# Three-layer macaron transformer: loads reordered, statistics split, small tasks moved between engines, a newly planned order

### What is the reference?

```python
x = x + 0.5 * ffn_block(layernorm(x))      # layer 0
x = x + alibi_attention(layernorm(x))      # layer 1: 16 heads of 8, softmax over all 1024 keys, @ Wo
x = x + 0.5 * ffn_block(layernorm(x))      # layer 2, the same weights as layer 0

def ffn_block(u):
    h = rms(u, n1_w)
    q, k, v = rms(heads(h @ wq.T), qn_w), rms(heads(h @ wk.T), kn_w), heads(h @ wv.T)
    ao = softmax(causal(q @ k.T / sqrt(8))) @ v @ wo.T ; ao[..., :32] = 0
    x1 = u + ao
    y = rms(x1, n2_w)
    w = top2_of_4(softmax(y @ gate_w.T))
    moe = w0*gelu(y@e0_up)@e0_down + w1*(silu(y@e1_w1)*(y@e1_w2))@e1_down \
        + w2*gelu(gelu(gelu(y@l1)@l2)@l3)@l4 + w3*gelu(gelu(y@e3_down)@e3_up)@e3_out
    moe[..., :32] = 0
    return x1 + moe
```

### Which lines change?

- The weights come in five transfers instead of two. The three parts for experts and output (`w_up`, `w_mid`, `w_down`), the constant rows of the second buffer (`keys1*`, `rows1*`) and the weights of layer 1's attention are issued only after the stack of the second chunk's keys; each waits in the planner for the one before. Steps wait for the part that they read.
- `p_stats` on GpSimd makes only the factor of the norm; a new step `p_rstd` makes the second factor, which `m_u` reads.
- `m_u` (the centred and scaled tokens, kept for the residual) goes from VectorE to GpSimd.
- The copy of the transposed maxima out of PSUM (`turn`) goes from VectorE to ScalarE.
- ScalarE starts with a small square root.
- The planner: new urgencies, both costs of a change (`RELUCTANCE`, `CUT_RELUCTANCE`) are 0, DMA transfers follow each other instead of each having a fixed landing time, other estimates of durations. As the durations of table and cut changes are added only where that cost is above 0, the planner now adds none. So every engine's order is new.

```diff
+WEIGHTS = {"w_early": ("wq", "gate"), "w_up": ("gate", "wo"), "w_mid": ("wo", "d0"), "w_down": ("d0", "aq"), "w_attn": ("aq", None)}
+LATE = ["w_up", "w_mid", "w_down"] + [f"{k}1{e}" for k in ("keys", "rows") for e in range(2)] + ["w_attn"]
 LOADS = ["x0", "vectors", "w_early", "heads"] + [f"x{c}" for c in range(1, len(PREP[0]))] + \
-        [f"{k}{par}{e}" for par in range(2) for k in ("keys", "rows") for e in range(2)] + ["w_late"]
-
-URGENCY = {'m_up': 58.5,
...
+def weight_load(part):
+
+    return next(n for n in WEIGHTS if weight_columns(n).start <= WAT[part] < weight_columns(n).stop)
...
-URGENCY = {'m_up': 58.5,
-           'm_ao': 70.2,
-           'm_down': 22.2,
-           'm_gate': 307.8,
...
+URGENCY = {'p_rstd': 60.2,
+           'm_up': -4.7,
+           'm_ao': 40.2,
+           'm_down': 107.1,
...
-RELUCTANCE = 3.0
+RELUCTANCE = 0
...
-CUT_RELUCTANCE = 1.0
-DMA_US = 2.2
-LANDING = {("load", "x0"): 3.5, ("load", "x1"): 4.0, ("load", "x2"): 6.0, ("load", "w_early"): 5.0, ("load", "heads"): 3.0,
-           ("load", "keys00"): 7.0, ("load", "keys01"): 7.0, ("load", "rows00"): 7.0, ("load", "rows01"): 7.0,
-           ("load", "keys10"): 9.0, ("load", "keys11"): 9.0, ("load", "rows10"): 9.0, ("load", "rows11"): 9.0,
-           ("load", "w_late"): 17.0, ("p_store",): 2.2, ("stack",): 4.6, ("rows2",): 5.0}
+CUT_RELUCTANCE = 0
+
+TRANSFER = {("load", "x0"): 0.8, ("load", "x1"): 0.8, ("load", "x2"): 1.5, ("load", "vectors"): 0.1, ("load", "heads"): 0.1,
+            ("load", "w_early"): 1.4, ("load", "w_up"): 2.5, ("load", "w_mid"): 2.8, ("load", "w_down"): 2.2, ("load", "w_attn"): 1.3,
+            ("load",): 1.7, ("p_store",): 0.8, ("stack",): 2.6, ("turn",): 0.3, ("rows2",): 3.4, ("m_x",): 0.5}
+LANDING_US = 1.7
...
     for name in LOADS:
-        step(("load", name), ("d", ISSUE_US, []))
+        after = []
+        if name in LATE:
+            at = LATE.index(name)
+            after = [("d", ("load", LATE[at - 1]) if at else ("stack", 0, 1, 1))]
+        step(("load", name), ("d", ISSUE_US, after))
...
-             ("v", 0.07 + 0.07 * na, [two and ("d", ("turn",) + two)]),
+             ("s", 0.07 + 0.11 * na, [two and ("d", ("turn",) + two)]),
...
+            ends = now + more + length(op)
+            if e == "d":
+                moving = max(moving, free_at[e]) + transfer(op[1])
+                ends = moving + LANDING_US
...
+                def wait_weights(part):
+
+                    load = weight_load(part)
+                    if load in ("w_early", "w_up"):
+                        pe_waits.wait_ge({"w_early": "v_early", "w_up": "v_late"}[load], sm, 1)
+                    else:
+                        pe_waits.wait_ge("d_" + load, sm, 16)
...
+                act_waits.wait_ge("v_ones", sm, 1)
+                act.activation(ROOT[:, 0:1], CMP[:, 0, 0, 0:1], ACT.Sqrt)
...
+                    elif s[0] == "turn":
+                        _, l, u, g = s
+                        i, n = NTH_UNIT[l, u, g], UNITS[l][u][1] * P
+                        if i >= 2:
+                            act_waits.wait_ge(f"d_max{i % 2}", sm, turned[SEQ[i - 2]])
+                        act_waits.wait_ge("t_ring", sm, nth["t", s])
+                        rows = len(max_rows(l, u)) * 4 * NC_ROWS
+                        act.activation(CTS[0:rows, i % 2, 0:n], ring_bank(s).bitcast(BF16)[0:rows, 0:n], ACT.Copy).then_inc(sm["s_turn"], 1)
...
-                    elif s[0] == "turn":
-                        _, l, u, g = s
-                        i, n = NTH_UNIT[l, u, g], UNITS[l][u][1] * P
-                        if i >= 2:
-                            dve_waits.wait_ge(f"d_max{i % 2}", sm, turned[SEQ[i - 2]])
-                        dve_waits.wait_ge("t_ring", sm, nth["t", s])
-                        rows = len(max_rows(l, u)) * 4 * NC_ROWS
-                        dve.tensor_copy(CTS[0:rows, i % 2, 0:n], ring_bank(s).bitcast(BF16)[0:rows, 0:n]).then_inc(sm["v_ring"], 1)
...
-                    elif s[0] == "m_u":
-                        _, l, c = s
-                        lo, n = DONE[l][c]
-                        old = former(EXPERT_CHUNKS, (l, c))
-                        if old:
-                            dve_waits.wait_ge("v_x", sm, nth["v", ("m_x",) + old])
-                        dve_waits.wait_ge("g_stats", sm, latest("g", [("p_stats", l, k) for k in
-                                                                chunks_over(l, (position(l, lo), position(l, n)))]))
-                        for t in range(n):
-                            at = position(l, lo + t)
-                            last = dve.tensor_scalar(UM[:, t, :], tile(at), MV[:, at, 0:1], RSTD[:, at:at + 1],
-                                                     ALU.subtract, ALU.mult)
...
                         if is_ffn(l):
-                            pool.tensor_scalar(RR[:, at], MV[:, at, 1], 1.0 + RMS_EPS, RMS_EPS * LN_EPS, ALU.mult, ALU.add)
+                            link(pool.tensor_scalar(RR[:, at], MV[:, at, 1], 1.0 + RMS_EPS, RMS_EPS * LN_EPS, ALU.mult, ALU.add))
                         else:
-                            pool.tensor_scalar(RR[:, at], MV[:, at, 1], LN_EPS, None, ALU.add)
+                            link(pool.tensor_scalar(RR[:, at], MV[:, at, 1], LN_EPS, None, ALU.add))
+                        pool.tensor_tensor(RR[:, at], RR[:, at], minus_half(n), ALU.pow).then_inc(sm["g_stats"], 1)
+                    elif s[0] == "p_rstd":
+
+                        _, l, c = s
+                        lo, n = PREP[l][c]
+                        at = slice(lo, lo + n)
+                        pool_waits.wait_ge("v_stats", sm, nth["v", ("p_stats", l, c)])
                         link(pool.tensor_scalar(RSTD[:, at], MV[:, at, 1], LN_EPS, None, ALU.add))
-                        pool.tensor_tensor(RR[:, at], RR[:, at], minus_half(n), ALU.pow)
-                        pool.tensor_tensor(RSTD[:, at], RSTD[:, at], minus_half(n), ALU.pow).then_inc(sm["g_stats"], 1)
+                        pool.tensor_tensor(RSTD[:, at], RSTD[:, at], minus_half(n), ALU.pow).then_inc(sm["g_rstd"], 1)
+                    elif s[0] == "m_u":
+                        _, l, c = s
+                        lo, n = DONE[l][c]
+                        old = former(EXPERT_CHUNKS, (l, c))
+                        if old:
+                            pool_waits.wait_ge("v_x", sm, nth["v", ("m_x",) + old])
+                        pool_waits.wait_ge("g_rstd", sm, latest("g", [("p_rstd", l, k) for k in
+                                                                chunks_over(l, (position(l, lo), position(l, n)))]))
+                        for t in range(n):
+                            at = position(l, lo + t)
+                            last = pool.tensor_scalar(UM[:, t, :], tile(at), MV[:, at, 0:1], RSTD[:, at:at + 1],
+                                                      ALU.subtract, ALU.mult)
+                        last.then_inc(sm["g_u"], 1)
                     elif s[0] == "p_square":
                         _, l, c, w = s
                         n = made(l, c, w)[1] * P
@@ -1519,8 +1569,7 @@
...
-                        sp.wait_ge(sm["v_ring"], nth["v", s])
+                        sp.wait_ge(sm["s_turn"], nth["s", s])
...
```

More of the change, by code:

```diff
@@ L280 @@
-URGENCY = {'m_up': 58.5,
-           'm_ao': 70.2,
-           'm_down': 22.2,
-           'm_gate': 307.8,
[L284 to L318, removed]
+        [f"{k}0{e}" for k in ("keys", "rows") for e in range(2)] + LATE
@@ new lines, in weight_columns @@
+def weight_columns(name):
+    first, end = WEIGHTS[name]
+    return slice(WAT[first], WAT[end] if end else WCOLS)
+def weight_load(part):
[4 more added lines that the diff above has]
+           'm_down': 107.1,
+           'm_gate': 305.0,
+           'ones': 14.5,
+           'p_split': -211.4,
+           'p_store': -265.7,
+           'm_square': 22.5,
+           'm_rexp': -13.7,
+           'values': -389.3,
+           'evac': 188.3,
+           'm_u': -266.9,
+           'p_sum': 63.8,
+           'm_route': 63.2,
+           'max': -2.5,
+           'p_stats': -194.0,
+           'score': 1.7,
+           'm_out': -89.7,
+           'p_qk': 420.2,
+           'split': 135.8,
+           'turn': 121.3,
+           'stack': -285.3,
+           'p_norm': -57.5,
+           'p_spread': 209.6,
+           'p_root': -174.3,
+           'out': 55.8,
+           'm_norm': 411.2,
+           'p_turn': -141.5,
+           'm_x': -385.9,
+           'm_yturn': -245.4,
+           'load': -240.4,
+           'p_square': 385.9,
+           'm_logits': 6.6,
+           'm_rms': 57.4,
+           'diag': -4.5,
+           'm_aturn': 183.8,
+           'p_v': 351.9,
+           'rescale': 13.1,
+           'rows2': -106.1}
@@ L334 @@
+TRANSFER = {("load", "x0"): 0.8, ("load", "x1"): 0.8, ("load", "x2"): 1.5, ("load", "vectors"): 0.1, ("load", "heads"): 0.1,
```

(90 more changed lines are left out.)

### What did one profiled run look like?

How to read it: one execution, slowest core, us unless ns; L and a number is a source line. 1 busy time by engine, 2 the same in 40 slices (tenths; PEclk the granted TensorE clock), 3 DMA queues, 4 the chain that set the end, 5 groups by cost and what they waited for, 6 DMA issues and landing times.

```text
span 575.7 us, 11945 instructions; the slowest of 8 cores (569.4 to 575.7 us)
## 1 busy us (share of the span) xinstructions
PE 489.0 (85%) x4808; PEld 238.0 (41%) x4808; DVE 406.1 (71%) x748; ACT 370.4 (64%) x513; POOL 140.2 (24%) x381
## 2 busy tenths in 40 slices
PE   3667989999898999988787888989899987998965
PEld 2544357346433733552122222342234444564544
DVE  4227895976878687687679879886895738578114
ACT  2415468688677676468565676659778793756832
POOL 6235331351233033203010100040311253312110
PEclk9557899999999999699989989998899998899979
DMA  8964710022050003303200000000700033000000
GB/s 148 247 137 113 126 18 2 1 65 50 2 112 3 1 3 66 82 2 83 29 1 2 3 2 0 3 3 2 159 10 2 19 69 71 15 2 13 3 1 9
DMA packets 37232, 24.21 MB, mean 42 GB/s; under 512 B 5832, under 2 KB 35768, under 8 KB 37048
## 3 DMA queue, kind: packets, MB, share of 16 engines
q1 hardware_dynamic: 37176, 23.44, 19.7%
HBM read 14.10 MB, written 8.91 MB: 40 GB/s over the span
## 4 chain that ended last, share of the span: by engine, by line
PE 54%; DVE 21%; ACT 12%; issue 5%; POOL 3%; DMA 3%; SPq 1%; POOLq 0%; DVEq 0%; ACTq 0%
PE PS L914 16%; DVE NM L1168 15%; PE PS L893 9%; ACT EXPS L1045 8%; PE PS L1015 8%; PE PS L865 8%; PE PS L840 4%; PE PS L1024 3%; DMA scratch_parts<-PARTS 2%; PE PS L937 1%; DVE WS L1385 1%; PE PS L957 1%; PE PS L881 1%; DMA KS<-scratch_parts 1%; DVE WD L1381 1%
## 5 line engine op out<-in xcount | busy, mean ns | idle before, releaser
L1168 DVE TENSOR_REDUCE NM<-PS 128x2 f32<-128x1024 f32 (+1 forms) x248 | 293.2, 1215 | 60.5 <-PE PS L872 31.2
L1045 ACT ACTIVATE EXPS<-PS 128x1024 f32<-128x1024 f32 (+1 forms) x280 | 247.6, 933 | 90.6 <-PE PS L893 88.4
L914 PE MATMUL PS<-EXPS,V 128*32 128x256 f32 (+2 forms) x1984 | 161.3, 403 | 3.0 <-ACT EXPS L1045 2.0
L893 PE MATMUL PS<-QS,KS 64*128 64x256 bf16 (+2 forms) x992 | 104.0, 283 | 28.4 <-DVE NM L1168 16.1
L865 PE MATMUL PS<-KS,QS 64*128 64x512 bf16 (+1 forms) x544 | 100.9, 389 | 18.5 <-ACT EXPS L1045 5.9
L893 PEld LDWEIGHTS PS<-QS,KS 64*128 64x128 bf16 x992 | 32.5, 95 | 118.1 <-issue 38.4
L1455 POOL CAST CT<-NM 128x8 bf16<-128x8 f32 (+2 forms) x44 | 8.8, 200 | 249.4 <-DVE NM L1182 131.9
L914 PEld LDWEIGHTS PS<-EXPS,V 128*32 128x32 f32 x1984 | 41.7, 110 | 51.9 <-issue 35.5
L865 PEld LDWEIGHTS PS<-KS,QS 64*128 64x128 bf16 x544 | 26.2, 97 | 73.1 <-issue 24.4
L1015 PE MATMUL PS<-HID,W 128*128 128x256 f32 x228 | 55.5, 400 | 0.8 <-ACT HID L1133 0.7
L1015 PEld LDWEIGHTS PS<-HID,W 128*128 128x128 f32 x228 | 44.7, 201 | 8.9 <-ACT HID L1133 2.3
(11 more groups left out here) (121 smaller groups left out, 454.5 us busy)
## 6 DMA issues: line engine op xcount, KB each, us to landing
KS<-scratch_parts SPq DMA_DIRECT2D x16, 192.0 KB, 4.6
scratch_parts<-PARTS SPq DMA_DIRECT2D x15, 192.0 KB, 2.5
QS<-scratch_parts SPq DMA_DIRECT2D x14, 192.0 KB, 4.4
scratch_parts<-PARTS SPq DMA_DIRECT2D x18, 128.0 KB, 2.0
W<-weights SPq DMA_DIRECT2D x1, 2050.0 KB, 16.8
QS<-query_rows SPq DMA_DIRECT2D x6, 256.0 KB, 9.6
KS<-scratch_parts SPq DMA_DIRECT2D x4, 384.0 KB, 6.1
scratch_parts<-PARTS SPq DMA_DIRECT2D x3, 384.0 KB, 2.8
```

The source lines that it names most:

```text
L893: last = pe.matmul(ring_bank(s, BANK, e)[:, i * n * P:(i + 1) * n * P], KS[at, par, 2 * g + q, kt * P:(kt + 1) * P], QS[at, par, 2 * g + q ...
L914: last = pe.matmul(to[32 * j:32 * j + 32, (lo - a0) * P:na * P], V[:, l % 2, kt, VW * h:VW * h + 32], exps(l, u, g, kt)[:, j, :], start=(k ...
L1045: act.activation(planes, both_banks(of, many * w).rearrange("p e (q n) -> p e q n", q=many), ACT.Exp)\
L1168: dve.tensor_reduce(least, both_banks(of, many * n).rearrange("p e (q n) -> p e q n", q=many), AXX, ALU.max, negate=True).then_inc(sm["v_r ...
```

### How long did it take before?

| what | before |
|---|---|
| median of 3 runs | 577.75 us |
| lowest / highest | 575.19 / 611.86 us |
| profiled execution, its own time | 577.47 us |
| span of the profiled execution, slowest core | 575.7 us |
| PE busy | 489.0 us (85%) |
| DVE busy | 406.1 us (71%) |
| ACT busy | 370.4 us (64%) |
| POOL busy | 140.2 us (24%) |
| DMA | 24.21 MB, mean 42 GB/s |

### What was expected?

TensorE, busy 85%, was taken to bound most of the span, with DMA bounding the start. 577.7 us less 8 for the start and 1 for the rest gave about 568.5; predicted 568 us, range 557 to 580.

### Did it help?

The edit cost 5.1% of the run time.

The changed kernel takes 606.06 us (median of 4 runs, 604.5 to 607.58) against 576.84 us before. The ratio is 1.0511, 95% interval 1.046 to 1.0562: about 29 us slower. In some runs the cores of one die show a lower granted clock and the kernel takes longer (611.86 us once before), and all medians and ratios from here on are of the other runs.

A forecast was written before the change was run, and what follows sets the result against it.

The forecast's parts named there:

- The opening: Start of the run: first key-part store about 4 us instead of 9.81, reading back about 5; 8 us gained in all.
- The late weights: Weights whose loading is postponed come in by about 50 us, ahead of the first expert near 80 us.
- VectorE's relief: After the start, VectorE loses 12.6 us of copies and 3.6 us of centred tokens; counted as 2 us gained.
- The table loads: On ScalarE, ten more loads would put 13 us, mostly off the path; 1 us taken back.
- the strongest way to the other side: Planner interleaves gelu and exp, ScalarE changes tables 40 times more often, about 590 us; slower by over 2%: chance 0.10.

### Why was the prediction wrong?

**The main cause.** The changed kernel is 29 us slower, for the most part because its new order makes ScalarE change function tables between single exponentials of attention and single gelus of the experts. 38 loads, 46.5 us, are on its chain of waits, against 5 loads, 6.4 us, before. With Tanh for Gelu (the experts then compute another function, but Tanh needs no load between exponentials) and every engine's order kept, the kernel fell from 5.1% over the kernel before to 0.4% over it, about 27 us. The same substitution in the kernel before gained 2 us. The difference, 25 us, is the price of the loads in their new places. The 4.4 us left are in the new order itself. With Tanh in both kernels the stretch of layer 1 is 8.5 us longer in the new order and the rest a few us shorter; why is open.

**The opening: right on the DMA, wrong in size.** Predicted: with the late loads away a first store lands in 4 us instead of 9.81, and the opening gains 8 us. The stores and read-backs did land sooner (median 2.8 us, at most 6.0), and the first stacks were issued 7.6 us earlier. What was moved is 2050 KB of weights and 1 MB of constant rows, so the 2.5 MB of weights in the prediction was too much. But the first attention group ended only 3.8 us earlier: with the wait for DMA gone, TensorE's work for the third chunk, ahead of the maxima in its order, set the start of the first pass of maxima, 36.77 us against 37.41. The term should have been 4 us. And with all the program's changes in the old order, 3.6 us at the first group were 0.9 us at the last. The late weights were issued only from 46.3 us on, and so were not in by 50 us as predicted, but TensorE, whose first expert step began at 86.8 us, never waited for them.

**VectorE's relief: counted as 2 us, worth nothing.** The step took VectorE's share of the chain times what it loses. With all the program's changes in the old order the kernel took 577.5 us, ratio 1.0015: TensorE's waits for VectorE fell by 2.9 us, those for ScalarE rose by 4.2 us and those for GpSimd's splits by 1.6 us. A copy of maxima takes 386 ns on ScalarE and took 286 ns on VectorE, a tile of centred tokens 798 ns on GpSimd against 341 ns.

**The table loads: the step that failed.** I saw that the planner no longer counts them, guessed ten more, and put them at 1 us because ScalarE is busy 64% of the span and they would be "mostly off the path". The number was near: 13 more. The price was not: the loads in their new places cost 25 us. I priced additional loads by ScalarE's slack over the whole span; but in the stretches with experts ScalarE became the busiest engine, 22.27 of 25 us from 132 to 157 us, and there loads that had been hidden came onto the path too. The reason that I gave for more loads did not hold either. With the urgency of the expert steps set to the new -4.7 in the kernel before, whose planner counts table loads, there were 54 of them and 613.0 us; with the old 58.5 in the changed kernel, whose planner does not, there were 31. The new urgency, which I did not price at all, brings them. So that the guess of ten came near was luck. The mechanism was named as the strongest way to the other side, with 40 more loads at 590 us, and slower by over 2% was given one chance in ten. 13 more, badly placed, made 606 us.

The Trainium skill, "ScalarE: Activation LUTs", section "Table sets: the hidden batching unit", advises to batch activation calls by set, not by function. The runs agree: tanh between exponentials loaded nothing, gelu between them loaded twice.

### What carries over to other kernels?

When a scheduler gets new priorities, look for the stretch in which two kinds of steps can now take turns on one engine, and price what a turn costs by the load of that engine there, not by its mean load. A load of a table cost next to nothing while its engine had slack (0.1 us each before) and half its length on average once two functions alternated on it (0.7 of 1.28 us). Counting the cost in the scheduler is no guard if a priority outweighs it: with loads counted at 3.0 and the experts' urgency 63.2 lower, the kernel before went from 36 loads to 54. And when a transfer at the start gets faster, read what TensorE's list holds ahead of the first consumer: it caps the gain.

### What did the runs show of the hardware?

A change of table took ScalarE the 1283 ns of the load and nothing beside it. From the timeline of the changed kernel: an expert's function ends at 146.57 us, the load starts at 146.58 us and takes 1.28 us, the next exponential starts at 147.87 us. The Trainium skill, "ScalarE: Activation LUTs", section "What ACT_TABLE_LOAD costs", states 1283 ns for the load and about 1380 ns more for a drain, 2.66 us in all; the first number agrees, the second is not seen in this case, where 0.01 us is left between load and next instruction, and the measurement decides.

PE's busy time rose with the waits, though its work is the same: 503.7 us against 492.1 us with Tanh for Gelu in the same order. In the stretch of the experts of the second chunk the granted clock was 0.90 with the gaps on PE and 1.00 without. The down projections show 4.2 of the 11.6 us, changed kernel first, with Tanh second:

```profile
L1065 PE MATMUL PS<-W,HID 128*128 128x96 f32 x192 | 27.1, 308 | 3.1 <-ACT HID L1185 2.3 <-DVE HID L1405 0.8
```

```profile
L1065 PE MATMUL PS<-W,HID 128*128 128x96 f32 x192 | 22.9, 277 | 0.8 <-DVE HID L1405 0.8
```

Nearly all of it lies in the first two chunks, 32 projections each: 4.81 and 6.94 us, against 3.81 us for each with Tanh. The second 32 stand right behind the timeline above. PE had been busy 1.74 of 3.00 us and then 0.96 of 2.40 us; from 155.4 to 160 us its granted clock was 0.50, the 1.2 GHz level, and the median of these projections is 421 ns against 275 ns over all of them. With Tanh the granted clock was 1.00 over the same 32. So some 3 us of the loss at this spot come by way of the clock, behind the gaps on PE that stand where ScalarE loads tables. It is not a lower clock of the whole run: the profiled cores' means are 0.935 in the changed kernel and 0.927 with Tanh. How much of the other 7.4 us is the clock was not separated; the busy time of a waiting PE is modelled.
